# Two layers of state-space mixers, attention and experts on eight cores: expert products interleaved within a pair of units, and three small reorders

**Profile.** The page is one execution under the profiler, slowest core; times in us unless marked ns, Lnnn a source line. Parts: engine busy times, 40 slices in busy tenths (PEclk is TensorE's granted clock), DMA queues, the critical chain, the costliest instruction groups (busy, mean ns, idle before and its releaser), DMA issues.

```text
span 241.9 us, 5481 instructions; the slowest of 8 cores (239.3 to 241.9 us)
## 1 busy us (share of the span) xinstructions
PE 228.5 (94%) x2074; PEld 160.8 (66%) x2074; DVE 136.5 (56%) x476; ACT 126.5 (52%) x327; POOL 3.4 (1%) x14
## 2 busy tenths in 40 slices
PE   8899989999989999999998989999989899999993
PEld 8777657778665787557664555665777766567672
DVE  2337767686765369795264218143656897931461
ACT  2437877769666678644332233122749668343140
POOL 1000000000000000000000003000000000000000
PEclk9999999999999999999999999999999999999999
DMA  6999999999140421991599979989799640000000
GB/s 135 296 302 278 303 320 334 339 345 339 78 131 0 124 96 35 244 285 53 183 280 319 337 258 306 333 262 325 222 309 319 219 98 3 0 3 0 3 3 30
DMA packets 13799, 47.45 MB, mean 196 GB/s; under 512 B 1336, under 2 KB 6856, under 8 KB 12744
## 3 DMA queue, kind: packets, MB, share of 16 engines
q1 hardware_dynamic: 13480, 46.45, 61.9%
q10 hardware_dynamic: 288, 0.59, 0.7%
HBM read 46.86 MB, written 0.17 MB: 194 GB/s over the span
## 4 chain that ended last, share of the span: by engine, by line
PE 82%; DVE 7%; ACT 5%; issue 3%; DMA 1%; DVEq 0%; ACTq 0%
PE banks L1275 15%; PE banks L1300 7%; PE banks L622 5%; PE banks L87 4%; PE banks L613 4%; PE banks L2206 4%; PE banks L2185 4%; PE banks L666 3%; PE banks L2192 3%; PE banks L634 3%; PE banks L1287 2%; PE banks L644 2%; PE banks L2061 2%; PE banks L2070 2%; PE banks L849 2%
## 5 line engine op out<-in xcount | busy, mean ns | idle before, releaser
L1275 PE MATMUL banks<-k_raw,l_kv 128*32 128x256 f32 (+1 forms) x640 | 36.8, 381 | 0.0
L680 ACT ACTIVATE k_raw<-k_raw,at_nb 128x256 f32<-128x256 f32 (+1 forms) x64 | 28.3, 443 | 13.4 <-DVE at_nb L703 13.2
L1275 PEld LDWEIGHTS banks<-k_raw,l_kv 128*32 128x32 f32 x640 | 19.7, 110 | 14.5 <-issue 2.5
L1385 DVE TENSOR_TENSOR x_x_g<-l_kv,banks 128x256 f32<-128x256 f32 x20 | 8.3, 419 | 29.5 <-ACT l_kv L1360 29.5
L1360 ACT ACTIVATE l_kv<-banks 128x256 f32<-128x256 f32 x20 | 7.7, 385 | 26.5 <-PE banks L1275 26.4
L703 DVE CUSTOM_DVE_ANT_0 k_raw<-banks,k_small 128x256 f32<-128x256 f32 (+1 forms) x64 | 19.0, 352 | 4.3 <-PE banks L636 4.3
L1300 PE MATMUL banks<-k_raw,x_x_g_t 128*32 128x256 f32 (+1 forms) x320 | 19.7, 379 | 0.6 <-issue 0.6
L713 DVE TENSOR_SCALAR k_raw<-k_raw,at_ri 128x256 f32<-128x256 f32 (+1 forms) x64 | 16.1, 316 | 0.6
L613 PE MATMUL banks<-at_hn_t,k_raw 128*128 128x256 f32 x64 | 15.3, 382 | 0.6 <-DVE at_pt_b L719 0.6
L1300 PEld LDWEIGHTS banks<-k_raw,x_x_g_t 128*32 128x32 f32 x320 | 10.4, 110 | 7.8 <-issue 1.1
L1366 ACT ACTIVATE x_x_g_t<-banks 128x512 f32<-128x512 f32 x10 | 6.0, 596 | 16.1 <-PE banks L1287 16.1
(11 more groups left out here) (367 smaller groups left out, 439.1 us busy)
## 6 DMA issues: line engine op xcount, KB each, us to landing
k_raw<-in_x_w SPq DMA_DIRECT2D x32, 768.0 KB, 14.7
k_raw<-in_x_w SPq DMA_DIRECT2D x6, 1088.0 KB, 11.7
k_raw<-in_wq_tiles SPq DMA_DIRECT2D x4, 512.0 KB, 11.4
k_raw<-in_x_w SPq DMA_DIRECT2D x2, 960.0 KB, 12.5
k_raw<-in_wo_tiles SPq DMA_DIRECT2D x3, 512.0 KB, 11.6
k_raw<-in_in_w SPq DMA_DIRECT2D x1, 1344.0 KB, 10.0
k_raw<-in_in_w SPq DMA_DIRECT2D x1, 1160.0 KB, 14.3
k_raw<-in_delta SPq DMA_DIRECT2D x1, 1024.0 KB, 15.4
```

Source lines behind the costliest of these rows:

```text
L680: op = self.nc.scalar.activation(p, p, ACT.Exp, scale=-1.0, bias=self.nb[:, u % 2, n:n + 1], accum_out=self.rs[:, u % 2, n:n + 1])
L1275: mm = self.nc.tensor.matmul(self.ps_uv[u % 2][rows, i * 2 * FS0:(i + 1) * 2 * FS0], self.buf["x"][:, c, first:first + Q1], self.moving(tu ...
```

**Starting point.**

- median of 3 runs (lowest to highest): 243.0 us (242.81 to 244.38)
- the profiled execution: 243.63 us
- its span on the slowest core (all cores): 241.9 us (239.3 to 241.9)
- TensorE: matmuls, weight loads: 228.5 us (94%), 160.8 us (66%)
- VectorE, ScalarE, GpSimd: 136.5 us (56%), 126.5 us (52%), 3.4 us (1%)
- chain that ended last: TensorE, VectorE, ScalarE, issue, DMA: 82%, 7%, 5%, 3%, 1%
- up products (L1275), down products (L1300): 36.8 us, 19.7 us
- granted TensorE clock of the cores: 0.993 to 1.000

**Computes.**

```python
x = L0_attn_x                                   # (4, 256, 256), float32
xn = _layernorm(x)
x = x + mixer0(xn) + ffn0(xn)                   # mixer: scan with 8 heads; ffn0: attention and experts
xn = _layernorm(x)
x = x + mixer1(xn) + ffn1(xn)                   # mixer: scan with 64 heads; ffn1: 16 experts, top 6

def attention(h, wq, wk, wv, wo):               # in ffn0: 32 query heads, 8 key heads of 64
    scores = jnp.einsum('bhqd,bhkd->bhqk', q, k) / jnp.sqrt(D)
    attn = jax.nn.softmax(jnp.where(causal, scores, lowest), axis=-1)
    return jnp.einsum('bhqk,bhkd->bhqd', attn, v).reshape(b, s, NH * D) @ wo

def moe(t, gate_w, w1, w2, w3):                 # in ffn0: 8 experts of 1024, top 2
    probs = jax.nn.softmax(t @ gate_w, axis=-1)
    topw, topi = jax.lax.top_k(probs, 2)
    combine = zeros.at[rows, topi].add(topw / topw.sum(-1, keepdims=True))
    gated = jax.nn.relu(jnp.einsum('th,ehf->etf', t, w1)) * jnp.einsum('th,ehf->etf', t, w3)
    return jnp.einsum('eth,te->th', jnp.einsum('etf,efh->eth', gated, w2), combine)
```

**Patch.** The order of work at four places.

- Within pairs 2 to 9 of layer 0's experts TensorE goes up, down, up, down instead of up, up, down, down. The first pair and the tail keep their order.
- In attention VectorE copies part b of unit 2j before it normalizes unit 2j + 1, not behind it.
- In the assignment of slots the mask of the two token tiles is made by two independent operations, the first with the flag as a second factor; before, one operation made both and a second one, chained to it, multiplied the first tile by the flag.
- At the head of layer 1 the projection of tile 5 stands before `pe_decays` on TensorE, and ScalarE takes the next tile's projection before its own `act_decays`.

```diff
     def dve_1(self, dve):
         nc = self.nc
-        op = nc.vector.tensor_scalar(self.m[:], self.router.rank[:], TOP0 - 0.5, None, ALU.is_lt)
-        self.chain(dve, op)
-        nc.vector.tensor_scalar(self.m[:, 0], self.m[:, 0], self.flag, None, ALU.mult).then_inc(self.masked, 1)
+        nc.vector.tensor_scalar(self.m[:, 0], self.router.rank[:, 0], TOP0 - 0.5, self.flag, ALU.is_lt, ALU.mult).then_inc(self.masked, 1)
+        nc.vector.tensor_scalar(self.m[:, 1], self.router.rank[:, 1], TOP0 - 0.5, None, ALU.is_lt).then_inc(self.masked, 1)
...
-        pe.wait_ge(self.masked, 1)
+        pe.wait_ge(self.masked, TT)
...
-        dve.wait_ge(self.masked, 1)
+        dve.wait_ge(self.masked, TT)
...
         for j in range(a.NP):
+            a.take_pt_b(dve, 2 * j)
             a.normalize(dve, 2 * j + 1)
-            a.take_pt_b(dve, 2 * j)
             if j == a.NP - 1:
                 mixer.dve_dt(dve)
...
         for p in range(1, experts.NP + 1):
-            if p < experts.NP:
+            if p == 1:
                 experts.pe_ups(pe, 0, p)
-            if p == 1:
                 pe.wait_ge(mixer_in.gate_took, 1)
-            experts.pe_downs(pe, 0, p)
+                experts.pe_downs(pe, 0, p)
+            else:
+                for v in (2 * p, 2 * p + 1):
+                    if p < experts.NP:
+                        experts.pe_up(pe, 0, v)
+                    experts.pe_down(pe, 0, v - 2)
             beside(2 * p)
             if p < experts.NP:
                 experts.pe_turns(pe, 0, p)
...
         turns.pe_heads(pe, mixer.exponents)
+        mixer.pe(pe, 5)
         turns.pe_decays(pe)
-        for n in range(5, len(tiles)):
+        for n in range(6, len(tiles)):
             mixer.pe(pe, n)
...
         mixer.act_take(act, 4)
+        mixer.act_take(act, 5)
         turns.act_decays(act)
-        mixer.act_take(act, 5)
         experts.act_silu(act, 0)
```

**Estimate beforehand.** TensorE, busy for 94% of the span and carrying 82% of the chain of waits, was taken as the bound. Gains 1.3 + 0.2 + 0.4 - 0.1 = 1.8 us gave 241.2 us, likely between 239.9 and 242.8.

**Effect.** The edit cost 1.4% of the run time.

The changed kernel takes 247.1 us (median of 6 runs, 246.2 to 248.7) beside 244.2 us for the kernel before in all its runs up to then; the ratio is 1.014, with a 95% interval of 1.007 to 1.020. The forecast was 241.2 us.

The account below looks back on a forecast made before the run.

Parts of the forecast that it names:

- attention: Layer 0's attention: copying first removes TensorE's two waits of 0.5 and 0.7 us; with a smaller gap, 1.3 us gained.
- the router: Slot masks: two chained mask operations become independent, so about 0.2 us of a 0.6 us wait goes.
- layer 1: Head of layer 1: a 1.0 us projection fills TensorE's 1.0 us wait; much turns into later waits, 0.4 us gained.
- the shorter cover of the second gate: Experts' pairs: one down group (0.87 us) plus first transposes and side work covers the 0.9 us gate; 0.1 us lost.
- the smaller gap of 0.2 us: Attention: one smaller gap of about 0.2 us, counted with the two copy waits in the 1.3 us.
- Weights released earlier: Experts: alternation releases weights earlier, but TensorE never waits for them; no gain counted.
- The strongest counter-case: Experts: the second turn of each of eight pairs waits some 0.25 us for its gate, costing 2 us: 243.2 us.

**Why the prediction was wrong.**

The prediction was a gain of 1.8 us (243.0 to 241.2), made of 1.3 us in attention, 0.2 us in the router and 0.4 us in layer 1, less 0.1 us in the experts. Measured was a loss of 1.4% (interval 0.7 to 2.0%).

**The main cause is the alternation of up and down products in pair 2 of the experts.** With the old order back in all pairs the kernel took 241.7 us instead of 247.1; with the old order back in pair 2 alone 243.1 us. So of 5.4 us that the alternation cost, pair 2 brought 4.0 and pairs 7 and 8 brought 1.4. It costs in two ways:

1. *The failed step.* The prediction said that the shorter cover of the second gate "just suffices" and that the experts lose 0.1 us. It counted only the gate's way to its own transposes, and for these it was right: pairs 3, 4, 6 and 9 are as long as before within 0.04 us. But VectorE and ScalarE have side work behind the second gate and the second relu that TensorE needs right behind the transposes (in pair 2 the weights of the slots and two silus of the mixer). All of it moved about 0.87 us, one group of down products, later in the pair. In pairs 2, 7 and 8 it had less slack than that, TensorE waited, and these pairs took 0.69, 0.44 and 0.83 us more: 1.96 us (a core without the long stop), where 0.1 was counted. With the old order in these three pairs and alternation in the others the kernel took 241.5 us, with no alternation at all 241.7 us. The trace before shows it: the weights of the slots were ready at 116.51 us and the matmul behind them started at 116.76 us.

2. *A step that the prediction did not have.* In four of eight profiled cores TensorE then stopped for 2.0 to 2.5 us in the middle of a group, in pair 3, 6 us after the wait of pair 2, because its next 16 KB of instructions came late: their packet started at 121.6 to 122.3 us, 3.8 to 4.6 us behind the start of a burst of weights, where before it started at 116.3 to 118.3 us, between 1 us ahead of the burst and 0.2 us behind its start. In two of the cores the granted clock fell to the lower level (1.2 GHz) behind the stop (0.52 in 3.5 us of core 0; 15 matmul records took 1.93 us instead of 0.81). The Trainium skill states in "TensorE: Matmul & The Clock Gate", section "Part 1: The HAM clock gate", that the clock has these two levels and follows TensorE's activity; the trace agrees, with a granted clock of 1.00 before the stop. The time of the kernel is that of the slowest core, and in each of its six runs two to four cores took 243.9 us or longer; only one of the runs was traced, so that they had the same stop is inferred. Two runs show the cause from both sides. With TensorE's program untouched and the burst 4 us later, the stop was gone in all cores (244.5 us). With the burst untouched and the wait of pair 2 taken away by moving two pieces of VectorE's and ScalarE's work ahead, it was gone too (243.6 us), the alternation still in place. When only one of the two pieces was moved, 0.5 us of the wait and the stops remained (248.7 us). That the packet was late is thus shown to hang on the burst and on the wait in the alternating order, each in one traced run of eight cores.

What stays open: whether the wait alone can do it. With the old order and a wait of the same length at the same place the profile showed no late packet, and six of ten runs took as long as the kernel before (ratio 1.001); four took 248.7 to 250.1 us with one long core each, and no trace tells why. In the traced runs the distance between the issue of the burst and TensorE's way on is about 1.1 us in both (115.00 to 116.17 us in the changed kernel, 116.74 to 117.87 us in this one), so why the packet got in before the burst there and not in the alternating order isn't explained.

The other terms:

- Attention: both waits for the copy went; 1.05 us gained, 1.3 counted. Right in mechanism, a little too large: the two waits were 0.52 and 0.67 us, and nothing is seen of the smaller gap of 0.2 us that was added to them.
- Router: 0.14 us gained, 0.2 counted.
- Layer 1: the wait of 1.0 us went, VectorE took over the chain, 0.42 us were left between the heads' transposes and the last operation, 0.4 counted.
- Together these three took 1.1% off the kernel before (interval 0.4 to 1.7%) when they ran without the alternation, so the 1.9 us counted for them lie within what was measured. The medians differ by 2.5 us, more than the 1.6 us of the three terms above. A gain that the prediction did not have is in it: in the kernel before some cores ran a stretch of layer 1 at half the clock (granted clock 0.50 for 3.4 us; 24 matmul records took 5.24 us instead of 3.57), and the slowest core was one with a lower mean clock in 32 of 41 runs; in 38 runs of five kernels that have the reorders and no long stop in their trace, one core of one run had such a clock. Which of the reorders does it wasn't tested.
- Weights released earlier bring nothing since TensorE never waits for them: right. That the same release sets the time of a burst, in which other transfers stand, was overlooked.
- The strongest counter-case named was a wait of 0.25 us for the gate in each of eight pairs. The size, 2 us, is that of the three waits, but the place isn't: in none of the eight pairs did the transposes wait for the gate.

**What to carry to other kernels.**

When work on the bottleneck engine is reordered, follow the helper engines' whole queues, not only the one result that the reorder is about: all that stands behind it moves by the same time, and what TensorE needs next may be at its end. An interleaving of a saturated engine removes nothing; it only redistributes slack, so look for the places with the least slack before it is applied to every iteration (here five pairs were free and three were not). And compare all cores: a stop with no releaser in the middle of a group, at the same record in several cores, is a sign of late instructions, and the burst of transfers that starts just before the packet can be moved by making its issue wait for a later step.

**What the runs showed of the hardware.**

- An instruction packet of 16 KB covers about 120 matmul records of these products, and at every stop at such a record, before and after the change, TensorE resumed 2.2 to 3.1 us after the start of a packet that itself took 0.9 to 1.7 us. In no core did TensorE start such a record less than 2.2 us after its packet's start.
- The stops are at fixed records: the long ones of the changed kernel are all one matmul record into the second group of down products of pair 3. Both kernels have smaller ones, up to 1.0 us, at the two block ends that follow (0.64 and 1.01 us in core 0 before). With them and the stretch at the lower clock in core 1 the cores of the kernel before differed by 2.6 us with the same work.
- A stop of 2.3 us in an otherwise saturated stretch was followed by a granted clock of 0.52 for 3.5 us in core 0; in cores 4 and 7, with stops of 2.0 us, it stayed at 1.00 in the 3.5 us behind. The length of the stop isn't what decided: with VectorE's piece alone moved ahead, stops of 1.99 us were followed by 3.4 us at the lower level in two cores and not in a third.
